# A recommender tower: rotated rows sent one step later, and replicated rows fetched from sixteen stored copies

## The chip, the cores and the metric

The kernel runs on 1 core of one Trainium2 chip. The time is that of the whole program on the device, in microseconds (us); three runs of the kernel before took 3137.16, 3149.96 and 3150.29 us, so the median is 3149.96 us.

## The reference

For each of B = 2048 samples, 39 embedding rows of 16 numbers are gathered from 39 tables. Three layers of pairwise field products follow, each contracted with its own weights, and then a small perceptron:

```python
x0 = xk = e                                   # (2048, 39, 16)
for idx, (W, b) in enumerate(params):         # W: (39, fk, 128), fk = 39, 64, 64
    z = relu(einsum('bhd,bkd,hks->bsd', x0, xk, W) + b)
    if idx != 2:
        xk = z[:, :64]; direct.append(z[:, 64:])
    else:
        direct.append(z)
z = concatenate(direct, axis=1).sum(-1)       # (2048, 256)
h = relu(concatenate([z, dense_ctx], 1) @ W_top1 + b_top1)
y = relu(h @ W_top2 + b_top2) @ W_top3
```

## The kernel before

**Tiles.** The 2048 samples are 16 tiles of 128, and the 16 numbers of an embedding are 4 groups of 4. One *step* handles one *chunk*: one tile and one group, 512 columns wide, so there are 64 steps in a row. A step is called (t, q), its chunk c = 4t + q.

**Items.** In every step VectorE (DVE) makes 24 products, the *items* of lines 86 to 98. Each multiplies rows of x0 by the feature maps of the layer before; TensorE (PE) contracts each item with weights into PSUM. The order is written by hand: items 0 to 9 are pairs 0 to 9 of layer 1; items 10 to 16 are pairs 7 to 9 of layer 2 of the chunk before (the *tail*) mixed with the four items of layer 0 of the chunk after; items 17 to 23 are pairs 0 to 6 of layer 2 (the *head*). An item of kind "whole" goes to PE in fp32. The other kinds are split into a rounded high part by ScalarE (ACT, `round_hi`) and a low part (`make_lo`), which DVE makes for kind V and GpSimd (POOL) for kind G; PE then runs three passes. A step has 5 whole pairs and 15 split ones, 6 of kind V and 9 of kind G.

**Replicated pairs.** An item of layers 1 and 2 needs two rows of x0, each spread over 64 partitions. The function `replicate` (lines 355 to 367), run by SP's queue, fetches them from the DRAM tensor x0rows: ten pairs for each chunk, each pair in two transfers to 64 partitions, 20 transfers of 256 KB, in the order 7, 8, 9, 0, ..., 6. Pairs 7 to 9 have two buffers. Pairs 0 to 6 have one, so pair j of the next chunk can be sent only when head item j has been multiplied (the wait on s_prod, L362), and it is needed again at item j of the next step. DVE waits for it on s_rep (L575).

**Rotated rows.** Layer 0 needs x0 rotated by 0 to 19 fields. `stack_copy` (L650) copies the transposed rows from PSUM to x0stack, `store_rows` (L323) stores 39 and 21 of them to x0rows, and `rotations` (L334) fetches 20 rotations into x0rot by three transfers of 39 partitions, 14 KB each. For chunk c + 2 ACT's program does the first two at item 18 (STACK_PLACE) and the third at item 23 (ROT_PLACE) of step c, as its `step` (L679) has it; the products that read x0rot are in step c + 1, from item 12 on.

**Gathers.** POOL sends the 39 gathers of a tile during four steps; ACT's `spread` (L641) copies them at item 6 of every step with q = 2. POOL holds back the next gathers in that step until after its fourth low part (GATHER_PLACE).

Each buffer of low parts is one of four, and a slot comes free when PE has used it. The prologue sends the chunks 0 and 1 from SP's queue; the last two steps send no more rotations, since there is no chunk after.

Of the kernel before, what the change touches and what calls it, by code (L numbers as in the profile page):

```python
# [37 lines left out]
S = 128  # L38
HALF = S // 2
# [3 lines left out]
CHUNK = LANES * P  # L43
CHUNKS = BT * Q
ROT = 3
ROWS0 = ROT * F
ROTATIONS = list(range((F + 1) // 2))
T0 = -(-len(ROTATIONS) // ROT)
ROWS = F + ROT * T0
T1 = (F + 1) // 2  # L50
I0 = (T0 + 1) // 2
TILES0 = [tuple(range(2 * j, min(2 * j + 2, T0))) for j in range(I0)]
I1 = T1 // 2
# [3 lines left out]
SPREAD_PLACE = 6  # L57
TRANSPOSE_PLACE = 13
STACK_PLACE = 18
ROT_PLACE = 23  # L60
DIRECT1_PLACE = 2
RELU2_PLACE = 1
MAPS1_PLACE = 5
# [15 lines left out]
F32 = mybir.dt.float32  # L79
# [70 lines left out]
def place(items, k):  # L150

    return k - len(TAIL) if items is FIRST_ITEMS else k
# [12 lines left out]


def dlrm_tower(nc, tables, ids, dense_t, ident, w0a, w0b, w1_whole, w2_whole, w_split, cin_bias, wt1, bt1,
               wt2, bt2, wt3, x0rows, logits, out):
    with ExitStack() as ctx:
        def sb(name, shape, dt=F32):  # L170
            return ctx.enter_context(nc.sbuf_tensor(name, shape, dt))
# [4 lines left out]
        def sem(name):  # L176
            return ctx.enter_context(nc.semaphore(name))
# [62 lines left out]
        s_spill = sem("s_spill")  # L240
        s_reload = sem("s_reload")
        s_store = sem("s_store")
        s_rot_start = sem("s_rot_start")
        s_rot = sem("s_rot")
        s_rep = [sem(f"s_rep{j}") for j in range(I1)]
# [37 lines left out]
        def pair(parity, j):  # L283

            return x0rep[:, j + (TWICE if parity and j >= HEAD2 else 0), :, :]
# [37 lines left out]
        def store_rows(eng, n, parity):  # L323
# [7 lines left out]
            for at_row, rows in ((0, F), (F, ROWS - F)):  # L331
                eng.dma_start(x0rows[parity, at_row:at_row + rows, :], x0stack[0:rows, :]).then_inc(s_store, 16)

        def rotations(eng, n, parity):  # L334

            eng.wait_ge(s_store, 32 * (n + 1))
            eng.nop(nofuse=True)
            if not isinstance(n, int) or n > 0:
                c = n - 2
                eng.wait_ge(s_prod, upto(c, at(c, 0, I0 - 1)))  # L340
                eng.nop(nofuse=True)

            start = isinstance(n, int) and n == 0
            groups = ((0, 2, s_rot_start), (2, T0 - 2, s_rot)) if start else ((0, T0, s_rot),)
            for first, tiles, landed in groups:
                for i in range(ROT):
                    rows = x0rows[parity, T0 * i + first:T0 * i + first + 1, :]
                    rows = bass.AP(rows.tensor, rows.offset, [[CHUNK, F], [1, tiles * CHUNK]])
                    eng.dma_start(x0rot[F * i:F * (i + 1), first:first + tiles, :].rearrange("p a n -> p (a n)"),
                                  rows).then_inc(landed, 16)  # L350

        @block.sync
        def _(sp):

            def replicate(n, parity):

                c = n - 1
                for j in list(range(HEAD2, I1)) + list(range(HEAD2)):
                    if (not isinstance(n, int) or n > 0) and (2, j) in [x[:2] for x in items_of(c)]:

                        sp.wait_ge(s_prod, upto(c, at(c, 2, j)))
                        sp.nop(nofuse=True)  # L362
                    for i in range(2):
                        rows = x0rows[parity, 4 * j + 2 * i:4 * j + 2 * i + 1, :]
                        rows = bass.AP(rows.tensor, rows.offset, [[0, HALF], [1, 2 * CHUNK]])
                        sp.dma_start(pair(parity, j)[HALF * i:HALF * (i + 1), :, :].rearrange("p b n -> p (b n)"),  # L366
                                     rows).then_inc(s_rep[j], 16)

            def spill(t):

# [28 lines left out]
                load_ids(1, i)  # L399
            sp.wait_ge(s_wlo, 1)  # L400
            store_rows(sp, 0, 0)
            rotations(sp, 0, 0)
            replicate(0, 0)
            store_rows(sp, 1, 1)
            rotations(sp, 1, 1)
            step(0, 0)
            load_ids(2, 0)
# [119 lines left out]
        def _(dve):  # L527
# [32 lines left out]
            def product(c, q, k):  # L560

                layer, j, _ = items_of(c)[k]
                out = product_of(q, c, k)
                wait_prod_free(c, k)
                if layer == 0:
                    rotate(c + 1, j, out)
                    return
                chunk, parity, maps, made = c, q % 2, maps1, s_maps1
                if layer == 2:
                    maps, made = maps2, s_maps2  # L570
                    if j >= HEAD2 and k < at(c, 2, 0):
                        chunk, parity = c - 1, (q + 1) % 2
                if j == 0:
                    dve.wait_ge(made, 2 * (c + 1))
                dve.wait_ge(s_rep[j], 32 * (chunk + 1))  # L575
                nc.vector.tensor_tensor(out, pair(parity, j), twice(maps), ALU.mult) \  # L576
                    .then_inc(s_prod, 1)

# [61 lines left out]
        def _(act):  # L640
# [9 lines left out]
            def stack_copy(n):  # L650
                act.wait_ge(s_xt, n + 1)
                wait_past(act, s_store, 32 * n)
                nc.scalar.activation(x0stack[:, :], ps_x[0:ROWS0, :], ACT.Copy).then_inc(s_stack, 1)

            def relu_maps(z, layer, rows, maps, contracted, done):
# [23 lines left out]
            def step(t, q):  # L679
                c = Q * t + q  # L680
                items = items_of(c)
                more, first = items is not LAST_ITEMS, items is FIRST_ITEMS
                ahead = more and items_of(c + 1) is not LAST_ITEMS
                head = at(c, 2, 0)
                for k, (layer, j, kind) in enumerate(items):
                    if k == head:
                        if not first:
                            act.wait_ge(s_prod, upto(c, at(c, 2, I1 - 1)))
                        relu_maps(ps_z1, 1, HALF, maps2, upto(c, I1 - 1), s_maps2)
                    if kind != WHOLE:  # L690
                        round_hi(c, q, k)
                    if k == SPREAD_PLACE and q == 2 and ahead:
                        spread(t + 1)
                    if k == place(items, STACK_PLACE) and ahead:
                        stack_copy(c + 2)
                        store_rows(act, c + 2, q % 2)
                    if k == place(items, ROT_PLACE) and ahead:
                        rotations(act, c + 2, q % 2)
                    if k == head + DIRECT1_PLACE:
                        relu_direct(ps_z1, 1, 0, q % 2, s_direct1)  # L700
                    if k == head + RELU2_PLACE and not first:
                        relu2(c - 1, (q + 1) % 2, upto(c, at(c, 2, I1 - 1)))
# [280 lines left out]
```

## Time and profile before

| | us |
|---|---|
| median of 3 runs | 3149.96 |
| the profiled execution, its own time | 3165.39 |
| its span, first to last instruction | 3163.3 |
| PE busy | 2570.1 (81%) |
| DVE busy | 2187.2 (69%) |
| POOL busy | 2131.0 (67%) |
| ACT busy | 1407.8 (45%) |
| mean granted TensorE clock | 0.908 of full speed |

The span is one profiled execution. The engines' busy times overlap, and an engine's idle time matters only on the chain that ends last. L366 is line 366 of the kernel before.

### The profile page before, as it was taken

To read this page: it belongs to the slowest core of one execution; us is meant where nothing else is said; L and a number is where in the kernel's file an instruction comes from. 1 tells how busy PE (TensorE), PEld (TensorE's weight loads), DVE (VectorE), ACT (ScalarE), POOL (GpSimd) and SP (SyncE) were. 2 spreads that over 40 slices of the span, in tenths; PEclk is the share of its full clock that TensorE was granted. 3 is DMA by queue.
4 is the path that set the end of the run, shared out by engine and by line. 5 is a ranking of instruction groups with operands and counts; after the bars stand their busy time and mean duration, and the time that the engine had idled before them with its cause. 6 is when DMAs were issued, how large, how long until landed. Compare 5 with 4: busy or idle time off the path is not lost.

```text
span 3163.3 us, 34929 instructions
## 1 busy us (share of the span) xinstructions
PE 2570.1 (81%) x8424; PEld 1622.1 (51%) x8424; DVE 2187.2 (69%) x1943; ACT 1407.8 (45%) x1571; POOL 2131.0 (67%) x1332
## 2 busy tenths in 40 slices
PE   0687887798788788788788878779778788878889
PEld 0454554455555455455555555455455555555555
DVE  0577677677677677668668667767767767766872
ACT  1353444444344354444445344444434445444444
POOL 6576676676776776677677667667667677665560
PEclk9898899898898898899899889889889889889899
DMA  3776776676676676676677677677667667667650
GB/s 87 168 161 139 154 169 141 144 174 144 142 171 145 140 170 147 143 165 153 140 162 158 139 155 164 140 149 168 143 142 172 141 149 171 144 144 165 159 129 0
DMA packets 154033, 466.03 MB, mean 147 GB/s; under 512 B 44920, under 2 KB 59384, under 8 KB 146301
## 3 DMA queue, kind: packets, MB, share of 16 engines
q1 hardware_dynamic: 119334, 348.33, 47.2%
q10 hardware_dynamic: 14632, 111.63, 17.6%
q0 software_dynamic: 19968, 5.15, 1.8%
q14 instruction: 86, 0.70, 0.1%
q8 instruction: 13, 0.21, 0.0%
HBM read 455.13 MB, written 9.84 MB: 147 GB/s over the span
## 4 chain that ended last, share of the span: by engine, by line
DMA 41%; DVE 25%; issue 12%; PE 8%; SPq 8%; DVEq 1%; ACT 0%; POOL 0%; ACTq 0%; POOLq 0%
DMA x0rep<-x0rows 41%; DVE prod L576 8%; SPq L366 7%; DVE lo L319 7%; DVE prod L556 6%; DVE ps_v L576 4%; PE ps_z L779 3%; PE ps_z L791 2%; PE ps_z L818 2%; DVEq L575 0%; DVEq L290 0%; PE maps L889 0%; PE ps_v L889 0%; PE ps_z L907 0%; PE ps_z L870 0%
## 5 line engine op out<-in xcount | busy, mean ns | idle before, releaser
L319 POOL TENSOR_TENSOR lo<-prod,hi 128x1024 fp32r<-128x1024 f32 x576 | 1375.0, 2389 | 824.6 <-ACT hi L676 777.7
L576 DVE TENSOR_TENSOR prod<-x0rep,maps 128x1024 f32<-128x1024 f32 x896 | 1066.5, 1214 | 754.0 <-DMA x0rep<-x0rows 740.3
L791 PE MATMUL ps_z<-lo,w_hi 128*128 128x512 f32 x1920 | 787.9, 499 | 451.2 <-DVE lo L319 415.7
L676 ACT ACTIVATE hi<-prod 128x1024 fp32r<-128x1024 f32 x576 | 609.4, 1058 | 1157.8 <-DVE prod L576 1141.9
L779 PE MATMUL ps_z<-prod,w_sb 128*128 128x512 f32 (+1 forms) x2176 | 1106.4, 642 | 14.9 <-DVE prod L556 14.9
L818 PE MATMUL ps_z<-hi,w_lo 128*128 128x512 f32 x1920 | 827.1, 431 | 64.9 <-ACT hi L676 63.2
L818 PE MATMUL ps_z<-hi,w_hi 128*128 128x512 f32 x1920 | 764.0, 398 | 0.0
L791 PEld LDWEIGHTS ps_z<-lo,w_hi 128*128 128x128 f32 x1920 | 376.0, 202 | 730.3 <-DVE lo L319 449.9
L447 POOL DMA_INDIRECT emb<-tbl,ids_sb x624 | 598.6, 959 | 125.8 <-issue 89.5
L779 PEld LDWEIGHTS ps_z<-prod,w_sb 128*128 128x128 f32 (+1 forms) x2176 | 449.7, 207 | 407.8 <-issue 350.0
L676 ACT ACTIVATE hi<-ps_v 128x1024 fp32r<-128x1024 f32 x384 | 393.1, 1024 | 337.0 <-DVE ps_v L576 322.5
L319 DVE TENSOR_TENSOR lo<-ps_v,hi 128x1024 fp32r<-128x1024 f32 x384 | 467.5, 1218 | 47.6 <-PE ps_z L791 24.7
L576 DVE TENSOR_TENSOR ps_v<-x0rep,maps 128x1024 f32<-128x1024 f32 x384 | 470.0, 1224 | 29.4 <-DVE lo L319 12.2
L818 PEld LDWEIGHTS ps_z<-hi,w_lo 128*128 128x128 f32 x1920 | 367.4, 191 | 189.3 <-ACT hi L676 77.9
L818 PEld LDWEIGHTS ps_z<-hi,w_hi 128*128 128x128 f32 x1920 | 366.1, 191 | 107.1 <-issue 30.1
L556 DVE TENSOR_TENSOR prod<-ps_x,x0rot 117x1024 f32<-117x1024 f32 (+1 forms) x256 | 266.2, 1081 | 62.9 <-DMA x0rot<-x0rows 62.9
L659 ACT ACTIVATE maps<-ps_z,cb_sb 64x512 f32<-64x512 f32 x256 | 166.7, 651 | 50.6 <-PE ps_z L779 44.0
L664 ACT ACTIVATE direct<-ps_z,cb_sb 64x512 f32<-64x512 f32 x128 | 86.5, 676 | 18.6 <-POOLq L471 17.0
L771 PE MATMUL ps_x<-ident_sb,emb_rot 128*117 128x128 f32 x256 | 39.9, 279 | 59.5 <-ACT emb_rot L647 59.5
L647 ACT ACTIVATE emb_rot<-emb 128x624 f32<-128x624 f32 x48 | 59.9, 1390 | 62.5 <-DMA emb<-tbl,ids_sb 62.5
L669 ACT ACTIVATE direct<-ps_z,cb_sb 128x512 f32<-128x512 f32 x64 | 43.9, 687 | 68.9 <-PE ps_z L779 37.9
L771 PEld LDWEIGHTS ps_x<-ident_sb,emb_rot 128*117 128x117 f32 x256 | 37.0, 184 | 68.3 <-issue 61.4
(54 smaller groups left out, 399.6 us busy)
## 6 DMA issues: line engine op xcount, KB each, us to landing
x0rep<-x0rows SPq DMA_DIRECT2D x1280, 256.0 KB, 5.6
x0rot<-x0rows ACTq DMA_DIRECT2D x186, 546.0 KB
emb<-tbl,ids_sb POOLq DMA_INDIRECT x624, 7.0
x0rows<-x0stack ACTq DMA_DIRECT2D x62, 78.0 KB
x0rows<-x0stack ACTq DMA_DIRECT2D x62, 42.0 KB
x0rep<-w_split SPq DMA_DIRECT2D x1, 1920.0 KB, 8.0
logits<-logit SPq DMA_DIRECT2D x15, 128.0 KB, 20.3
x0rep<-logits SPq DMA_DIRECT2D x1, 1920.0 KB, 7.8
```

The source lines that it names most:

```text
L319: op(lo[:, split_slot(q, c, k, LOS), :, :], product_of(q, c, k), hi[:, split_slot(q, c, k, HIS), :, :].bitcast(F32), ALU.subtract).then_in ...
L366: sp.dma_start(pair(parity, j)[HALF * i:HALF * (i + 1), :, :].rearrange("p b n -> p (b n)"), rows).then_inc(s_rep[j], 16)
L447: pool.indirect_dma_start(emb[:, f, :], None, tables[f][:, :], bass.IndirectOffsetOnAxis(ap=ids_sb[:, f:f + 1], axis=0)).then_inc(s_gather ...
L556: nc.vector.tensor_tensor(out[0:ROWS0, 0:tiles, :], ps_x[0:ROWS0, None, :].broadcast_to([ROWS0, tiles, CHUNK]), x0rot[0:ROWS0, 2 * j:2 * j ...
L576: nc.vector.tensor_tensor(out, pair(parity, j), twice(maps), ALU.mult) \
L659: nc.scalar.activation(maps[half:half + HALF, :], z[rows:rows + HALF, :], ACT.Relu, bias=cb_sb[rows:rows + HALF, layer:layer + 1]).then_in ...
L664: nc.scalar.activation(direct[rows:rows + HALF, parity, 0, :], z[rows:rows + HALF, :], ACT.Relu, bias=cb_sb[rows:rows + HALF, layer:layer ...
L676: nc.scalar.activation(hi[:, split_slot(q, c, k, HIS), :, :], product_of(q, c, k), ACT.Copy).then_inc(s_hi, 1)
L771: last = nc.tensor.transpose(ps_x[0:ROWS0, P * d:P * (d + 1)], emb_rot[:, LANES * q + d, :], ident_sb[:, :])
L779: last = nc.tensor.matmul(z[:, :], w[0:rows, tile, :], x[0:rows, i, :], start=first and i == 0, stop=final and i == len(tiles) - 1)
L791: last = nc.tensor.matmul(z[:, :], w_hi[:, row, i, :], lo[:, lo_slot, i, :], start=False, stop=j == I1 - 1 and i == 1)
L818: nc.tensor.matmul(z[:, :], w[:, row, i, :], hi[:, hi_slot, i, :], start=j == 0 and i == 0 and w is w_lo, stop=False)
```

## The change

ACT sends the rotated rows of chunk c + 1 at item 1 of step c (ROT_PLACE = 1), which is the step that multiplies them, and no longer at item 23 of the step before. At item 8 (COPY_PLACE) it stores rows 0 to 19 and rows 20 to 39 of x0stack eight times each to a new DRAM tensor x0dup, so that sixteen copies lie one after the other. Each replicated pair then comes by one transfer to 128 partitions: partition p reads copy p // 8. SP's `replicate` first waits until both of these stores have landed (s_dup), and `stack_copy` waits for them too before it overwrites x0stack. The rows of a pair are now 2j, 2j + 1 in the one half and 20 + 2j, 20 + 2j + 1 in the other, and the weights are laid out to fit.

```diff
-ROT_PLACE = 23
+COPY_PLACE = 8
+ROT_PLACE = 1
...
+        def store_copies(eng, parity):
+            for i in range(2):
+                eng.dma_start(x0dup[parity, COPIES * i:COPIES * (i + 1), :, :].rearrange("c r n -> r c n"),
+                              x0stack[T1 * i:T1 * (i + 1), None, :].broadcast_to([T1, COPIES, CHUNK])) \
+                    .then_inc(s_dup, 16)
...
             def replicate(n, parity):
                 c = n - 1
+                sp.wait_ge(s_dup, 32 * (n + 1))
+                sp.nop(nofuse=True)
                 for j in list(range(HEAD2, I1)) + list(range(HEAD2)):
...
-                    for i in range(2):
-                        rows = x0rows[parity, 4 * j + 2 * i:4 * j + 2 * i + 1, :]
-                        rows = bass.AP(rows.tensor, rows.offset, [[0, HALF], [1, 2 * CHUNK]])
-                        sp.dma_start(pair(parity, j)[HALF * i:HALF * (i + 1), :, :].rearrange("p b n -> p (b n)"),
-                                     rows).then_inc(s_rep[j], 16)
+                    rows = x0dup[parity, 0:1, 2 * j:2 * j + 1, :]
+                    rows = bass.AP(rows.tensor, rows.offset, [[T1 * CHUNK, 2 * COPIES], [0, HALF // COPIES],
+                                                              [1, 2 * CHUNK]])
+                    sp.dma_start(pair(parity, j).rearrange("p b n -> p (b n)"), rows).then_inc(s_rep[j], 16)
...
             def stack_copy(n):
                 act.wait_ge(s_xt, n + 1)
                 wait_past(act, s_store, 32 * n)
+                wait_past(act, s_dup, 32 * n)
...
-                    if k == place(items, ROT_PLACE) and ahead:
-                        rotations(act, c + 2, q % 2)
+                    if k == ROT_PLACE and more and not first:
+                        rotations(act, c + 1, (q + 1) % 2)
+                    if k == COPY_PLACE and more and not first:
+                        store_copies(act, (q + 1) % 2)
```

ACT's program before, around the seam of two steps (hi<-prod and hi<-ps_v are `round_hi` of kinds G and V; the first hi<-ps_v after the x0rot transfers is item 0 of the next step):

```order
L659 ACTIVATE maps1<-ps_z0,cb_sb 64x512 [waits s_used]
L659 ACTIVATE maps1<-ps_z0,cb_sb 64x512
L664 ACTIVATE direct<-ps_z0,cb_sb 64x512 [waits s_sum]
L676 ACTIVATE hi<-prod 128x1024 [waits s_used,s_prod]
L349 DMA x0rot<-x0rows 39x3584 [waits s_store,s_prod]
L349 DMA x0rot<-x0rows 39x3584 x2
L676 ACTIVATE hi<-ps_v 128x1024 [waits s_used,s_prod]
L676 ACTIVATE hi<-prod 128x1024 [waits s_used,s_prod] x2
L676 ACTIVATE hi<-ps_v 128x1024 [waits s_used,s_prod]
```

The same seam now:

```order
L676 ACTIVATE maps1<-ps_z0,cb_sb 64x512 [waits s_used]
L676 ACTIVATE maps1<-ps_z0,cb_sb 64x512
L681 ACTIVATE direct<-ps_z0,cb_sb 64x512 [waits s_sum]
L693 ACTIVATE hi<-prod 128x1024 [waits s_used,s_prod]
L693 ACTIVATE hi<-ps_v 128x1024 [waits s_used,s_prod]
L693 ACTIVATE hi<-prod 128x1024 [waits s_used,s_prod]
L359 DMA x0rot<-x0rows 39x3584 [waits s_store,s_prod]
L359 DMA x0rot<-x0rows 39x3584 x2
L693 ACTIVATE hi<-prod 128x1024 [waits s_used,s_prod] x2
L693 ACTIVATE hi<-ps_v 128x1024 [waits s_used,s_prod]
L340 DMA x0dup<-x0stack 20x8x512 x2
```

The three x0rot transfers moved behind items 0 and 1 of the next step, and two x0dup stores were added behind item 8.

SP's queue before, the first pairs of a step in the loop:

```order
L366 DMA x0rep<-x0rows 64x1024 [waits s_prod]
L366 DMA x0rep<-x0rows 64x1024
L361 REGISTER_ALU
L366 DMA x0rep<-x0rows 64x1024 [waits s_prod]
L366 DMA x0rep<-x0rows 64x1024
L361 REGISTER_ALU
```

The same place now:

```order
L373 ISA [waits s_dup]
L381 DMA x0rep<-x0dup 128x1x1024 [waits s_prod]
L373 REGISTER_ALU
L381 DMA x0rep<-x0dup 128x1x1024 [waits s_prod]
L373 REGISTER_ALU
L381 DMA x0rep<-x0dup 128x1x1024 [waits s_prod]
```

Each pair became one transfer, and a wait for the stores stands ahead of the first of a step.

## Rows read from the trace of the kernel before

**Rows 1.** Page, the chain that ended last, shares by line.

```profile
DMA x0rep<-x0rows 41%; DVE prod L576 8%; SPq L366 7%; DVE lo L319 7%; DVE prod L556 6%; DVE ps_v L576 4%; PE ps_z L779 3%; PE ps_z L791 2%; PE ps_z L818 2%; DVEq L575 0%; DVEq L290 0%; PE maps L889 0%; PE ps_v L889 0%; PE ps_z L907 0%; PE ps_z L870 0%
```

**Rows 2.** Page, costliest groups: busy, mean ns, idle before and what ended it.

```profile
L576 DVE TENSOR_TENSOR prod<-x0rep,maps 128x1024 f32<-128x1024 f32 x896 | 1066.5, 1214 | 754.0 <-DMA x0rep<-x0rows 740.3
```

**Rows 3.** Timeline, DVE, one period: start, duration, [idle before <- releaser].

```profile
1518.72 1.22 DVE L576 TENSOR_TENSOR prod<-x0rep,maps 128x1024 f32<-128x1024 f32 x1 [11.42 <-DMA x0rep<-x0rows]
...
1555.93 1.22 DVE L576 TENSOR_TENSOR prod<-x0rep,maps 128x1024 f32<-128x1024 f32 x1 [4.41 <-DMA x0rep<-x0rows]
1565.90 1.22 DVE L576 TENSOR_TENSOR prod<-x0rep,maps 128x1024 f32<-128x1024 f32 x1 [8.75 <-DMA x0rep<-x0rows]
```

**Rows 4.** Timeline, SP's queue and ACT's: transfers sent in that period; last, a spread.

```profile
1525.67 19.22 SPq L366 DMA_DIRECT2D x0rep<-x0rows  x20
...
1544.35 0.35 ACTq L349 DMA_DIRECT2D x0rot<-x0rows  x1
...
1512.28 3.73 ACT L647 ACTIVATE emb_rot<-emb 128x624 f32<-128x624 f32 x3 [3.89 <-DMA emb<-tbl,ids_sb]
```

**Rows 5.** Windows: busy PE, PEld, DVE, ACT, POOL; granted clock; DMA share; GB/s.

```profile
1544.00:1546.00 2.00, 2.00 (x8) 1.15 (x7) 1.78 (x3) 1.84 (x3) 1.75 (x1) 1.00 1.05 248
...
1560.00:1562.00 2.00, 0.22 (x1) 0.00 (x0) 0.00 (x0) 0.00 (x0) 2.00 (x1) 1.00 0.93 147
...
3046.00:3048.00 2.00, 2.00 (x7) 0.96 (x6) 2.00 (x3) 0.31 (x1) 1.75 (x2) 1.00 1.01 225
...
3079.00:3080.00 1.00, 1.00 (x4) 0.38 (x2) 1.00 (x2) 0.90 (x2) 1.00 (x2) 1.00 1.02 430
...
3085.00:3163.30 78.30, 75.50 (x238) 39.42 (x236) 16.49 (x20) 32.56 (x49) 5.09 (x4) 1.00 0.00 0
```

**Rows 6.** Timeline, DVE, where the last rotations have been sent already.

```profile
3017.13 1.22 DVE L576 TENSOR_TENSOR prod<-x0rep,maps 128x1024 f32<-128x1024 f32 x1 [8.85 <-DMA x0rep<-x0rows]
...
3026.31 1.22 DVE L556 TENSOR_TENSOR prod<-ps_x,x0rot 117x1024 f32<-117x1024 f32 x1
...
3042.86 1.23 DVE L576 TENSOR_TENSOR ps_v<-x0rep,maps 128x1024 f32<-128x1024 f32 x1
...
3052.02 1.22 DVE L576 TENSOR_TENSOR prod<-x0rep,maps 128x1024 f32<-128x1024 f32 x1 [0.94 <-DMA x0rep<-x0rows]
```

**Rows 7.** Timeline, PE, back to back (the profile counts an fp32 matmul twice).

```profile
3034.91 4.46 PE L779 MATMUL ps_z<-prod,w_sb 117*128 117x512 f32 x10
...
3039.44 0.39 PE L818 MATMUL ps_z<-hi,w_hi 128*128 128x512 f32 x1
...
3043.71 0.39 PE L818 MATMUL ps_z<-hi,w_lo 128*128 128x512 f32 x1
...
3045.58 0.63 PE L791 MATMUL ps_z<-lo,w_hi 128*128 128x512 f32 x2
```

**Rows 8.** Timeline, POOL: gathers, low parts, lane sums.

```profile
1501.70 0.96 POOL L447 DMA_INDIRECT emb<-tbl,ids_sb  x1 [0.16 <-issue]
...
1523.45 2.36 POOL L319 TENSOR_TENSOR lo<-prod,hi 128x1024 fp32r<-128x1024 f32 x1 [12.50 <-ACT hi L676]
...
1528.18 2.39 POOL L319 TENSOR_TENSOR lo<-prod,hi 128x1024 fp32r<-128x1024 f32 x1
...
1541.25 1.31 POOL L465 TENSOR_TENSOR lanesum<-lanesum,direct 128x512 f32<-128x512 f32 x1
...
1544.25 2.39 POOL L319 TENSOR_TENSOR lo<-prod,hi 128x1024 fp32r<-128x1024 f32 x1 [0.32 <-POOL lanesum L468]
```

**Rows 9.** Tile x0rep: duration min/median/max, first and last start.

```profile
L576 DVE TENSOR_TENSOR ps_v<-x0rep,maps x384: 1218/1222/1230, 88.1 to 3077.6; 128x1024 f32<-128x1024 f32 x192
```

**Rows 10.** Page, DMA issues: count, KB each, median us to landing.

```profile
x0rep<-x0rows SPq DMA_DIRECT2D x1280, 256.0 KB, 5.6
x0rot<-x0rows ACTq DMA_DIRECT2D x186, 546.0 KB
...
logits<-logit SPq DMA_DIRECT2D x15, 128.0 KB, 20.3
```

More of the change, by code:

```diff
@@ L45 @@
 ROT = 3
+COPIES = 8
 ROWS0 = ROT * F
@@ L167, in dlrm_tower @@
 def dlrm_tower(nc, tables, ids, dense_t, ident, w0a, w0b, w1_whole, w2_whole, w_split, cin_bias, wt1, bt1,
-               wt2, bt2, wt3, x0rows, logits, out):
+               wt2, bt2, wt3, x0rows, x0dup, logits, out):
     with ExitStack() as ctx:
@@ L242, in dlrm_tower @@
         s_store = sem("s_store")
+        s_dup = sem("s_dup")
         s_rot_start = sem("s_rot_start")
@@ L362, in replicate @@
                         sp.nop(nofuse=True)
-                    for i in range(2):
-                        rows = x0rows[parity, 4 * j + 2 * i:4 * j + 2 * i + 1, :]
-                        rows = bass.AP(rows.tensor, rows.offset, [[0, HALF], [1, 2 * CHUNK]])
-                        sp.dma_start(pair(parity, j)[HALF * i:HALF * (i + 1), :, :].rearrange("p b n -> p (b n)"),
-                                     rows).then_inc(s_rep[j], 16)
+                    elif n == 1:
+                        sp.wait_ge(s_rep[j], 16)
+                        sp.nop(nofuse=True)
+                    rows = x0dup[parity, 0:1, 2 * j:2 * j + 1, :]
+                    rows = bass.AP(rows.tensor, rows.offset, [[T1 * CHUNK, 2 * COPIES], [0, HALF // COPIES],
+                                                              [1, 2 * CHUNK]])
+                    sp.dma_start(pair(parity, j).rearrange("p b n -> p (b n)"), rows).then_inc(s_rep[j], 16)
             def spill(t):
@@ L401, in _ @@
             store_rows(sp, 0, 0)
+            store_copies(sp, 0)
             rotations(sp, 0, 0)
@@ L404, in _ @@
             store_rows(sp, 1, 1)
+            store_copies(sp, 1)
             rotations(sp, 1, 1)
@@ L574, in product @@
                     dve.wait_ge(made, 2 * (c + 1))
-                dve.wait_ge(s_rep[j], 32 * (chunk + 1))
+                dve.wait_ge(s_rep[j], 16 * (chunk + 1))
                 nc.vector.tensor_tensor(out, pair(parity, j), twice(maps), ALU.mult) \
@@ L938, in pairs @@
         full[:F] = w
-        by_half = full.reshape(I1, 2, 2, HALF, S).transpose(0, 2, 1, 3, 4)
+        by_half = full.reshape(2, I1, 2, HALF, S).transpose(1, 2, 0, 3, 4)
         return np.ascontiguousarray(by_half.reshape(T1, P, S).transpose(1, 0, 2))
@@ L977 @@
     x0rows = nc.dram_tensor("x0rows", (2, ROWS, CHUNK), F32, kind="Internal").ap()
+    x0dup = nc.dram_tensor("x0dup", (2, 2 * COPIES, T1, CHUNK), F32, kind="Internal").ap()
     logits = nc.dram_tensor("logits", (P, 2, P * (BT - 1)), F32, kind="Internal").ap()
-    dlrm_tower(nc, tbl_aps, x0rows=x0rows, logits=logits, out=out, **aps)
+    dlrm_tower(nc, tbl_aps, x0rows=x0rows, x0dup=x0dup, logits=logits, out=out, **aps)
     arrays.update(tables)
```

## The prediction

> **What bounds the kernel now.** I read the chain of waits first: 41% of the span is DVE waiting for replicated pairs [rows 1]. The groups say how much idle time that is: 740.3 us ahead of DVE's products [rows 2]. Then one period in the timeline of DVE [rows 3]. From item 6 of one step (1518.72) to item 6 of the next (1565.90) it takes 47.2 us, and DVE waits for a pair twice, 4.41 us ahead of item 5 and 8.75 us ahead of item 6: 13.2 us in each period. The steps run from the first product at 88.1 [rows 9] to 3085 [rows 5], so a step is 2996.9 / 64 = 46.8 us; the rest is a lead-in of 88.1 and an end of 78.3.
>
> Why are pairs 5 and 6 late? SP sends twenty transfers from 1525.67 on, and ACT its rotated rows from 1544.35 on [rows 4], just when the last head pairs are in flight. Before they meet, the engines are all busy at 248 GB/s; while they share them, a window shows 147 [rows 5]. The trace holds a trial of its own: after the last rotations have been sent, one more step of pairs comes without them. There item 6 follows item 6 after 3052.02 - 3017.13 = 34.9 us, and its wait is 0.94 us instead of 8.75 [rows 6]. So the collision, and not the pairs alone, makes the wait.
>
> **What a step costs without the waits.** DVE: 34.9 - 0.9 = 34.0 us.
>
> PE: eight high passes from 3043.71 to 3045.58 are 1.87, so 0.234 each; ten fp32 passes and one high pass from 3034.91 to 3039.44 are 4.53, so (4.53 - 0.23) / 10 = 0.43 each [rows 7]. A step has 15 split items of 6 passes (90 x 0.234 = 21.1), 17 whole matmuls that count twice (34 x 0.43 = 14.6) and four narrow transposes (a quarter of the columns, 0.4): 36.1 us. That is at the high clock, 2.4 GHz, which PE keeps when it is fed: the last 78.3 us show 75.5 busy at a granted 1.00 [rows 5].
>
> POOL: a low part and two gathers are 4.73 us (1523.45 to 1528.18), a low part 2.39, so a gather is 1.17; the lane sums take 3.0 (1541.25 to 1544.25) [rows 8]. Nine low parts (21.5), 39 / 4 gathers (11.4) and the sums: 35.9 us. POOL and PE are the next bound, two microseconds above DVE.
>
> The spread adds to POOL. Its last gather of a tile ends at 1502.66 [rows 8] and the spread starts only at 1512.28, held by that landing, and lasts 3.73 [rows 4]. Until the next high part, of about 1.1 us, POOL is 14.4 us away from work that needs it, with three low parts (7.2) to do meanwhile. That leaves up to 7.2 us idle every four steps, 1.8 per step. I take 1.5, near that row, for a landing in a slightly less loaded system; the low end, none at all, leaves PE's 36.1. **Step: 35.9 + 1.5 = 37.4 us.**
>
> **The change part by part.**
>
> *Rotations to item 1.* The three transfers (3 x 546 KB, 1.68 MB [rows 10]) are issued after items 0 and 1, about 2.7 us into the step, when the head pairs have mostly landed. They are needed at item 12. From item 0 (3042.86) to item 6 without its wait (about 3050.9) it is 8.0, and from item 6 (3017.13) to item 12 (3026.31) 9.2 [rows 6]: 17.2 us after the step's start, so 14.5 after the issue. At 225 GB/s [rows 5] they move in 7.5; a 256 KB transfer lands after 5.6 of which 1.2 are its movement [rows 10], so I add 4.4: 11.9. Margin 2.6. The upper bound is how long they could have hung in the old collision, 1544.35 to 1565.90 [rows 3, 4], 21.5. I take 12, since few pairs now compete. Cost: nothing, hidden by the ten items ahead.
>
> *Store of copies.* Two transfers, 640 KB, behind item 8, some 12.7 us into the step, on ACT's queue behind the rotations. ACT's own issue time of under 1 us is hidden: it idles over half the time. Landing: 0.65 MB at 225 GB/s is 2.9, plus 4.4, so 7.3 as the low end; the high end is the only store with a landing, 128 KB in 20.3 us [rows 10]. I take 7.3, because that store was of short pieces beside twenty pairs and this one meets an emptier stretch. So s_dup comes 20.0 us into the step. The Trainium skill speaks against this part ("DMA: Bandwidth & Descriptors", on why a DMA increments its semaphore by 16): a transfer is spread over the largest number of engines, at most 16, that divides the slowest dimension, so 20 rows would use 10 engines. By that the store would move in 4.7 us instead of 2.9; no row here shows the number of engines, and the sum keeps 7.3.
>
> *What queues behind the new wait.* SP's pairs 7, 8, 9 now start at 20.0, not at item 10 (about 16). Behind them the head pairs can start when their items are made, from about 24.6 on. Ten pairs and a landing must be through when item 6 is due, 37.4 + 8.0 = 45.4: (45.4 - 20.0 - 4.4) / 10 = 2.1 us a pair, that is 524 KB in 2.1 us, 250 GB/s. This is the number on which the forecast turns.
>
> *One transfer to 128 partitions.* Low end: the old rate, 225 GB/s with all engines busy. High end: 430 GB/s, which the reload of the logits shows, the only large 128-partition load late in the program [rows 5]. I take over 300, because the new transfer is like the second in shape and like the first only in reading rows repeatedly. So the pairs are in time and cost nothing. The Trainium skill ("SBUF — State Buffer", on the DMA port swizzle) says that 64 neighbouring partitions reach only half of the ports. The trace agrees, with 225 against 430; by it alone a pair would take 1.2 us in place of 2.3, and the sum would stay, since PE and POOL set the step. Half the issues on SP go too (20 to 10 a step), but SP is mostly waiting for head items.
>
> *Bytes.* A step moves 5.2 MB of pairs, 1.7 of rotations, 0.65 of copies: at 225 GB/s 34 us, just inside 37.4; at 430, 18.
>
> *Prologue.* Two stores of copies stand ahead of SP's first transfers: about 4 us.
>
> **Sum.** 88.1 + 64 x 37.4 + 78.3 + 4 = 2564 us of span, plus the 2.1 us by which the profiled execution's own time exceeds its span: 2566. That execution took 3165.39, the median of the runs is 3149.96, 0.5% less; so 2566 x 0.995 = **2555 us**, 19% below.
>
> **The rivals.**
>
> *Pairs or rotations a little late.* Should the pairs keep 225 GB/s, ten take 23.3 and item 6 is late by 20.0 + 23.3 + 4.4 - 45.4 = 2.3: a step of 39.7. Should the rotations need the 21.5 of the old collision, they are 7.0 late at item 12; DVE has 37.4 - 34.0 = 3.4 to spare, so a step of 41.0. Times 2700 to 2785. For it: sixteen engines read rows repeatedly as before, and the margin is small. Against: the step at the end of the trace, which at the old rate waited 0.94.
>
> *The collision only moves.* Rotations sent at 2.7 us still meet pairs 4 to 6, or meet the copies and then the tail pairs, and one wait like that ahead of item 6 stays: 34.0 + 8.75 = 42.8 us, 64 x 42.8 + 176, less 0.5%: 2900 us. For it: 147 GB/s where both were in flight [rows 5]. Against: pair 6 is issued about 4 us before the rotations are.
>
> *Slower: the copies land late.* SP works in order, so a late s_dup holds all ten pairs, and then the rotations run into the last of them. If the stores take the 20.3 us of the logits row, s_dup comes at 33.0, at the old rate the pairs are through at 33.0 + 27.7 = 60.7, and the period becomes 60.7 - 8.0 = 52.7 us, 3530 us in all. It decides from a landing of 14.4 us on at the old rate (12.7 + 14.4 + 27.7 - 8.0 = 46.8, today's step). For it: that row. Against: a third of it needs the old rate as well, and a step that waits leaves the engines empty.
>
> *No change:* the pairs' waits return in another place to the same length; only if the engines, at 34 us of work, were the bound already. The step without rotations excludes nearly all of it.
>
> **How the numbers follow.** Forecast 0.57; a little late 0.23; the collision moves 0.13; slower 0.04; no change 0.03. The low end of the range is PE alone with no idle time: 64 x 36.1 + 176, less 0.5%, 2475, so 2470. The high end takes in the late cases and stops short of the moved collision: 2810. That leaves out 0.2. A difference of 0.5% (16 us) is about what a measurement of this kernel can tell from none. Faster by more: 0.57 + 0.23 + 0.13 = 0.93; same 0.03; slower 0.04.
>
> **What would show it.** Right: DVE's wait for x0rep falls from 740 us to under 100; PE is busy for over 90% of the span, with a granted clock near 1.00; POOL or ACT's spread ends most of what idle time is left; DMA share falls to some six tenths, with windows above 300 GB/s in the head. Wrong: waits for x0rot ahead of the first rotated product in every step (rotations late); SP waiting on stores with the tail pairs sent past item 16 (copies late); windows with pairs alone still at 225 GB/s at a full share (no gain from 128 partitions); a DVE wait of 8 us at item 6 (collision moved).

## The result, and the profile after

| | us |
|---|---|
| the kernel before, median of 4 runs beside it | 3150.12 |
| the changed kernel, median of 4 runs | 2863.68 (2841.06 to 2883.08) |
| ratio, with its 95% interval | 0.9097 (0.9023 to 0.9171) |
| the profiled execution, its own time | 2857.32 |
| its span | 2855.5 |
| mean granted TensorE clock | 0.967 of full speed |

The kernel is 9% faster. The forecast was 2555 us in a range from 2470 to 2810: the sign was right, the size half of what was forecast, and the time lies above the range.

These rows of the page of the changed kernel are the engines' busy times, and then the chain, the costliest DVE group and the issues of pairs, which answer to [rows 1], [rows 2] and [rows 10]. The line of a group gives busy time, mean ns, idle time before and what ended it; a line of issues gives the count, KB each and the median to landing.

```profile
PE 2501.9 (88%) x8424; PEld 1569.7 (55%) x8424; DVE 2190.1 (77%) x1943; ACT 1411.0 (49%) x1571; POOL 2135.2 (75%) x1332
...
DMA x0rep<-x0dup 35%; DVE prod L592 11%; DVE lo L322 7%; DVE ps_v L592 7%; DVE prod L572 7%; PE ps_z L798 3%; PE ps_z L837 2%; PE ps_z L810 2%; DMA emb<-tbl,ids_sb 1%; POOL lo L322 1%; ACT hi L693 1%; DVEq L591 1%; DVEq L293 0%; PE maps L908 0%; PE ps_v L908 0%
...
L592 DVE TENSOR_TENSOR prod<-x0rep,maps 128x1024 f32<-128x1024 f32 x896 | 1067.2, 1212 | 408.7 <-DMA x0rep<-x0dup 405.1
...
x0rep<-x0dup SPq DMA_DIRECT2D x640, 512.0 KB, 7.7
```

Pairs still hold the chain: their transfers make up 35% of it, against 41%. That share is not DVE's waiting time. DVE's idle time ahead of its products fell by 335 us, from 740.3 (23% of the span) to 405.1 (14%), and the time by 286; PE is busy 88% of the span, not over 90%.

The waits by engine and line (total us, times, longest) tell which parts of the change came out as planned.

```profile
DVE prod L592 <- DMA x0rep<-x0dup: 405.1, 125, 8.9
...
DVE prod L572 <- DMA x0rot<-x0rows: 67.9, 3, 50.8
```

The rotations are late three times in all, 50.8 us of it once; sent in the step that uses them, they land in time. The pairs are late 125 times, about twice a step.

One period of the changed kernel, in DVE's timeline (start, duration, idle time before and its releaser). The row at 1499.26 is item 0 of a step, 1507.66 its item 5, 1516.18 its item 6; 1542.09 is item 0 of the next step and 1555.76 item 6 there.

```profile
1499.26 1.23 DVE L592 TENSOR_TENSOR ps_v<-x0rep,maps 128x1024 f32<-128x1024 f32 x1 [0.21 <-DVE lo L322]
...
1507.66 1.22 DVE L592 TENSOR_TENSOR prod<-x0rep,maps 128x1024 f32<-128x1024 f32 x1 [0.84 <-DMA x0rep<-x0dup]
1516.18 1.22 DVE L592 TENSOR_TENSOR prod<-x0rep,maps 128x1024 f32<-128x1024 f32 x1 [7.30 <-DMA x0rep<-x0dup]
...
1542.09 1.23 DVE L592 TENSOR_TENSOR ps_v<-x0rep,maps 128x1024 f32<-128x1024 f32 x1 [0.21 <-DVE lo L322]
...
1555.76 1.22 DVE L592 TENSOR_TENSOR prod<-x0rep,maps 128x1024 f32<-128x1024 f32 x1 [5.04 <-DMA x0rep<-x0dup]
```

The wait ahead of item 6 is still there (7.30 and 5.04 us, against 8.75 in [rows 3]); only that ahead of item 5 has gone, from 4.41 to 0.84. What ACT and SP send in the same stretch (rows of a transfer give its start, issue time and count):

```profile
1501.83 1.15 ACTq L359 DMA_DIRECT2D x0rot<-x0rows  x3
1520.84 0.70 ACTq L340 DMA_DIRECT2D x0dup<-x0stack  x2
...
1527.48 13.86 SPq L381 DMA_DIRECT2D x0rep<-x0dup  x10
...
1544.66 1.15 ACTq L359 DMA_DIRECT2D x0rot<-x0rows  x3
...
1560.42 0.70 ACTq L340 DMA_DIRECT2D x0dup<-x0stack  x2
```

Read these two fences together, and a ring shows. ACT sends the copies behind its rounding of item 8, and item 8 stands behind item 6 in DVE's order, which waits for pair 6. So the copies leave 4.7 us after item 6 (1516.18 to 1520.84), SP's first pair goes 6.6 us after that (1527.48), ten pairs later item 6 of the next step is released 28.3 us on (1555.76), and 4.7 us after that the next copies leave (1560.42). The sum, 39.6 us, is this period. It does not show that the ring is what makes the step long: 28.3 us of it are ten pairs at the rate they get, with the rotations among the last of them, and the experiments below part these. DVE's steps take 41.96 us in the mean: from the first product at 91.6 to the start of the end part at 2777, divided by 64.

The windows of the changed kernel (length, then busy PE, PEld, DVE, ACT, POOL; granted clock, DMA share, GB/s) show what the pairs get.

```profile
1512.00:1514.00 2.00, 0.86 (x4) 0.41 (x3) 0.00 (x0) 0.00 (x0) 1.84 (x2) 1.00 0.81 190
...
1516.00:1518.00 2.00, 0.00 (x0) 0.00 (x0) 1.82 (x2) 0.00 (x0) 1.84 (x2) 0.85 0.28 65
1518.00:1520.00 2.00, 1.41 (x3) 1.16 (x4) 2.00 (x3) 0.30 (x1) 0.34 (x1) 0.50 0.07 17
...
1522.00:1524.00 2.00, 2.00 (x5) 1.13 (x4) 2.00 (x2) 0.91 (x1) 1.85 (x2) 0.50 0.61 122
1524.00:1526.00 2.00, 2.00 (x10) 1.61 (x9) 1.97 (x3) 0.66 (x2) 1.98 (x2) 0.94 0.60 144
...
1536.00:1538.00 2.00, 2.00 (x6) 0.85 (x5) 2.00 (x3) 1.62 (x3) 1.86 (x2) 1.00 1.05 246
...
1546.00:1548.00 2.00, 2.00 (x7) 0.96 (x6) 2.00 (x3) 0.13 (x1) 1.82 (x3) 1.00 1.03 250
...
1552.00:1554.00 2.00, 2.00 (x7) 0.99 (x6) 0.00 (x0) 0.00 (x0) 1.99 (x2) 1.00 0.91 148
...
1556.00:1558.00 2.00, 1.56 (x7) 0.94 (x5) 2.00 (x2) 1.60 (x2) 0.00 (x0) 1.00 0.79 187
```

Pairs alone move at 246 GB/s with the engines' share full, which is the old rate of [rows 5], not the 430 that one transfer to 128 partitions was hoped to reach. With rotations in flight beside the last pairs the rate is 148, as before the change (147).

The single packets of this trace say what that low rate is made of. Of the 148 GB/s from 1552 on, 136 are the rotations' and 10 the pairs': almost all the pairs have been moved, and what is left are the last packets of the last pair. From 1550 to 1554, 21 pair packets of 4 KB start and 45 rotation packets of 14 KB. A pair packet takes 0.265 us and a rotation packet 1.05 us (medians of the run), so a pair packet that stands behind one of the long ones loses four times its own length. Item 6 needs the whole pair and, as these packets suggest, waits for its stragglers. From 1556 on the rotations are alone, at 187 GB/s.

After item 6 the DMA engines stand almost empty (17 GB/s at 1518), since SP waits for the copies. In that window PE runs at the lower level of its clock, granted 0.50 (1.2 GHz); in the wait ahead of item 6 it had been busy for only 0.86 of the 2 us from 1512 on, and not at all from 1516 to 1518. The stores of the copies, from 1522 to 1526, hold 0.61 and 0.60 of the engines.

The Trainium skill ("SBUF — State Buffer", "Can I just issue two DMAs to hit both halves?") says that the only way to reach all sixteen ports is one transfer that spans all 128 partitions. Such a transfer is sent here and moves at 246 GB/s, so in this case to span 128 partitions is not enough, which the page does not claim either; by its figure of about 436 a pair would move in an estimated 1.2 us, where these windows give 524 KB / 246 = 2.1. What this transfer lacks is the subject of the second group of experiments.

### The profile page after: what moved, and what is told of

Same layout as the page of the kernel before. It is cut to its first block, busy times and chain, and to the rows that moved or that the text cites. A ratio compares the mean times of both kernels' runs of the same rounds, so it can differ in the third digit from the quotient of the medians.

```text
span 2855.5 us, 34554 instructions
## 1 busy us (share of the span) xinstructions
PE 2501.9 (88%) x8424; PEld 1569.7 (55%) x8424; DVE 2190.1 (77%) x1943; ACT 1411.0 (49%) x1571; POOL 2135.2 (75%) x1332
## 4 chain that ended last, share of the span: by engine, by line
DMA 36%; DVE 32%; issue 14%; PE 9%; DVEq 2%; POOL 1%; ACT 1%; ACTq 0%; SPq 0%; POOLq 0%
DMA x0rep<-x0dup 35%; DVE prod L592 11%; DVE lo L322 7%; DVE ps_v L592 7%; DVE prod L572 7%; PE ps_z L798 3%; PE ps_z L837 2%; PE ps_z L810 2%; DMA emb<-tbl,ids_sb 1%; POOL lo L322 1%; ACT hi L693 1%; DVEq L591 1%; DVEq L293 0%; PE maps L908 0%; PE ps_v L908 0%
## 5 line engine op out<-in xcount | busy, mean ns | idle before, releaser
L592 DVE TENSOR_TENSOR prod<-x0rep,maps 128x1024 f32<-128x1024 f32 x896 | 1067.2, 1212 | 408.7 <-DMA x0rep<-x0dup 405.1
L798 PE MATMUL ps_z<-prod,w_sb 128*128 128x512 f32 (+1 forms) x2176 | 1053.8, 615 | 18.4 <-DVE prod L572 18.4
L810 PE MATMUL ps_z<-lo,w_hi 128*128 128x512 f32 x1920 | 753.8, 479 | 247.5 <-DVE lo L322 173.2
L810 PEld LDWEIGHTS ps_z<-lo,w_hi 128*128 128x128 f32 x1920 | 355.5, 194 | 530.6 <-DVE lo L322 212.0
L798 PEld LDWEIGHTS ps_z<-prod,w_sb 128*128 128x128 f32 (+1 forms) x2176 | 427.8, 197 | 388.5 <-issue 333.3
L572 DVE TENSOR_TENSOR prod<-ps_x,x0rot 117x1024 f32<-117x1024 f32 (+1 forms) x256 | 266.1, 1080 | 67.9 <-DMA x0rot<-x0rows 67.9
```

The costliest lines, as they stand in the source:

```text
L572: nc.vector.tensor_tensor(out[0:ROWS0, 0:tiles, :], ps_x[0:ROWS0, None, :].broadcast_to([ROWS0, tiles, CHUNK]), x0rot[0:ROWS0, 2 * j:2 * j ...
L798: last = nc.tensor.matmul(z[:, :], w[0:rows, tile, :], x[0:rows, i, :], start=first and i == 0, stop=final and i == len(tiles) - 1)
L810: last = nc.tensor.matmul(z[:, :], w_hi[:, row, i, :], lo[:, lo_slot, i, :], start=False, stop=j == I1 - 1 and i == 1)
```

## The experiments

Each ratio is that to the kernel before, run beside it on the same chip, with its 95% interval. The wait is DVE's for pairs ahead of products, in one profile. The medians come from different sets of runs: the kernel before took 3150.12 beside the change and 3161.79 to 3165.04 beside the others, so differences of medians across the table carry up to 0.5%, some 15 us.

| kernel | us | ratio | wait for pairs |
|---|---|---|---|
| the change | 2863.68 | 0.9097 (0.9023 to 0.9171) | 405.1 |
| rot_only | 2667.79 | 0.8433 (0.8408 to 0.8458) | 195.8 |
| copies_only | 3037.3 | 0.9601 (0.9582 to 0.9621) | 570.2 |
| copies_early | 2891.63 | 0.9108 (0.9053 to 0.9163) | 458.2 |
| same_row | 2578.52 | one run, beside 3165.04 | 0 |
| same_row_16x8 | 2914.51 | 0.9224 (0.9167 to 0.9282) | 469.6 |
| no_copies | 2766.08 | 0.8755 (0.8713 to 0.8796) | 321.9 |
| copies_elsewhere | 2765.19 | 0.8752 (0.8715 to 0.8788) | 342.1 |
| rot_at3 | 2593.83 | 0.8212 (0.8191 to 0.8234) | 76.0 |
| change_at3 | 2648.05 | 0.8359 (0.8344 to 0.8374) | 141.2 |
| no_copies_at3 | 2622.51 | 0.8286 (0.8269 to 0.8302) | 111.7 |

The theory to be tried was that the source's shape, sixteen rows read eight times each, keeps the pairs at the old rate, and that the wait for the copies then closes the ring. Its rivals: that reading a DRAM row many times over is what is slow, whatever the shape; that the traffic of the copies is the cost; that the collision with the rotations alone is.

### The halves of the change, apart

**rot_only** is the kernel before with the move of the rotations and nothing else.

```diff
-ROT_PLACE = 23
+ROT_PLACE = 1
...
-                    if k == place(items, ROT_PLACE) and ahead:
-                        rotations(act, c + 2, q % 2)
+                    if k == ROT_PLACE and more and not first:
+                        rotations(act, c + 1, (q + 1) % 2)
```

> The kernel before with only the rotations moved to item 1 of the step that uses them; pairs still come by two transfers to 64 partitions from x0rows, and there are no copies. Theory 1 (the moved rotations made the whole gain, the one transfer to 128 partitions is not faster, and the wait for the copies gives part of the gain back): faster than the change, 2560 to 2700 us, with SP's first pair sent about item 10 and a wait for pairs under 200 us in all. Theory 2 (the single transfer is what gained): close to the kernel before, 3000 to 3150 us, with the wait of 8 us at item 6 still there.

**copies_only** is the changed kernel with ROT_PLACE back at 23.

```diff
-ROT_PLACE = 1
+ROT_PLACE = 23
...
-                    if k == ROT_PLACE and more and not first:
-                        rotations(act, c + 1, (q + 1) % 2)
+                    if k == place(items, ROT_PLACE) and ahead:
+                        rotations(act, c + 2, q % 2)
```

> The change with the rotations put back to item 23 of the step before; copies and single transfers stay. Theory 1: no gain over the kernel before, and a loss by the late start of the pairs, 3150 to 3400 us. Theory 2: most of the gain is kept, 2850 to 2950 us.

The costliest DVE group of rot_only, as in [rows 2]:

```profile
L576 DVE TENSOR_TENSOR prod<-x0rep,maps 128x1024 f32<-128x1024 f32 x896 | 1066.4, 1214 | 205.5 <-DMA x0rep<-x0rows 195.8 <-PE ps_z L791 9.1
```

The move alone gives 15.7% where the whole change gives 9.0%; the copies with their single transfer give 4.0% when they come alone, and take some 200 us back (2863.68 - 2667.79 = 196; by the ratios 6.6% of the time before, 210) when they come on top of the move. In copies_only SP waits for the copies 1842.7 us in all, longest 33.2; its 3037.3 us lie between the ranges of both theories.

### The rate, and what sets it

**same_row** sends each pair from one row 128 times; **same_row_16x8** reads the same addresses, with the sixteen and eight of the change kept as dimensions of step 0. The two differ in the shape of the source alone.

```diff
-                    rows = bass.AP(rows.tensor, rows.offset, [[T1 * CHUNK, 2 * COPIES], [0, HALF // COPIES],
-                                                              [1, 2 * CHUNK]])
+                    rows = bass.AP(rows.tensor, rows.offset, [[0, P], [1, 2 * CHUNK]])
```

> The change with each pair read by a source of 128 rows at step 0, so that both halves get the rows of the first half (the products of the second half use the wrong rows); copies, waits and places stay. Theory P (with sixteen source rows each engine fills eight neighbouring partitions, two engines share a port in step, and 128 rows on both sides spread them over the ports): windows of pairs alone rise from 250 to 400 GB/s, and 2560 to 2680 us. Theory Q (reading rows repeatedly is what is slow): windows stay at 250 GB/s, 2820 to 2900 us.

```diff
-                    rows = bass.AP(rows.tensor, rows.offset, [[T1 * CHUNK, 2 * COPIES], [0, HALF // COPIES],
+                    rows = bass.AP(rows.tensor, rows.offset, [[0, 2 * COPIES], [0, HALF // COPIES],
```

> The run same_row once more (both halves get the first half's rows, so the second half multiplies the wrong ones), with the source of each pair written as 16 x 8 rows at step 0 in place of 128 rows at step 0: the same addresses are read, only the shape of the source differs. Theory P1 (the shape of the source decides how the 128 partitions are dealt to the engines): windows of pairs alone fall back to about 250 GB/s, and the time to 2820 to 2900 us. Theory P2 (what was fast is that all engines read one row instead of sixteen copies): 400 GB/s and about 2580 us, as in same_row.

Windows with pairs in flight, same_row (columns as above):

```profile
1560.00:1562.00 2.00, 2.00 (x8) 1.29 (x8) 1.78 (x3) 0.60 (x1) 1.92 (x2) 1.00 1.04 420
1562.00:1564.00 2.00, 2.00 (x9) 1.30 (x8) 2.00 (x2) 1.60 (x2) 1.68 (x2) 1.00 1.03 414
```

The same of same_row_16x8:

```profile
1514.00:1516.00 2.00, 2.00 (x6) 0.80 (x6) 2.00 (x2) 1.16 (x3) 2.00 (x1) 1.00 1.06 235
1524.00:1526.00 2.00, 2.00 (x7) 1.00 (x6) 2.00 (x3) 0.33 (x1) 1.98 (x2) 1.00 1.02 244
```

And the costliest DVE group of either, first same_row, then same_row_16x8:

```profile
L591 DVE TENSOR_TENSOR prod<-x0rep,maps 128x1024 f32<-128x1024 f32 x896 | 1060.4, 1213 | 0.0
```

```profile
L592 DVE TENSOR_TENSOR prod<-x0rep,maps 128x1024 f32<-128x1024 f32 x896 | 1068.1, 1214 | 471.5 <-DMA x0rep<-x0dup 469.6
```

Over the whole run, the page's row of SP's queue (packets, MB, share of the time of 16 engines), same_row first; 336 of these 350 MB are pairs:

```profile
q1 hardware_dynamic: 109774, 349.60, 38.9%
```

```profile
q1 hardware_dynamic: 109774, 349.60, 50.7%
```

This is the clearest pair of the study. From the same DRAM addresses to the same 128 partitions, a source written as one dimension of 128 moves at 414 to 420 GB/s, and one written as 16 by 8 at 235 to 244, in both cases with the DMA engines' share full; the times are 2579 and 2915, the latter just above the range of the theory that it bears out. The two windows of same_row are the fastest of its stretch; with stores beside the pairs, one shows 318. Over the whole run the same packets took 38.9% of 2576.7 us, which is 349 GB/s, against 50.7% of 2926.0, 236 GB/s, and the median pair packet took 0.159 us against 0.278. So reading a row many times is not what is slow, and the sixteen copies in DRAM bring little (the change has them, with the same 16 by 8, at 0.9097 against 0.9224): the shape of the source decides. The share says that all engines worked in either case; by what they were held in the 16 by 8 form (which partitions each of them writes, for instance) no row shows. The Trainium skill ("DMA: Bandwidth & Descriptors", on why a DMA increments its semaphore by 16) has the number of engines as the largest up to 16 that divides the slowest dimension of both sides, which is 16 for both forms; the full shares agree, and by that rule the number of engines is not what differs.

same_row also has the copies' wait in place, with rotations at item 1, and DVE never waits for a pair ahead of these products. At that rate neither the ring nor the rotations' meeting with the last pairs holds DVE.

### The copies: traffic or wait

**no_copies** leaves out the stores of copies in the loop, SP's wait for them and that of `stack_copy`; **copies_elsewhere** stores them to a part of x0dup that is not read, and SP does not wait but once, at the end of the program.

```diff
-                sp.wait_ge(s_dup, 32 * (n + 1))
+                sp.wait_ge(s_dup, 32 * (min(n, 1) + 1) if isinstance(n, int) else 64)
...
-                    if k == COPY_PLACE and more and not first:
-                        store_copies(act, (q + 1) % 2)
```

> The change without the stores of copies and without the waits for them from chunk 2 on; the pairs still come by one transfer from x0dup, which keeps the rows of chunks 0 and 1, so later products use old rows. Theory A (copies cost by their traffic or by the late start of the pairs, and the single transfers are as fast as the pairs of transfers): about the time of rot_only, 2630 to 2700 us. Theory B (the single transfer of 512 KB is itself worse than two of 256 KB): 2800 us or more.

```diff
-                sp.wait_ge(s_dup, 32 * (n + 1))
+                sp.wait_ge(s_dup, 32 * (min(n, 1) + 1) if isinstance(n, int) else 64)
...
-                        store_copies(act, (q + 1) % 2)
+                        store_copies(act, 2 + (q + 1) % 2)
...
-    x0dup = nc.dram_tensor("x0dup", (2, 2 * COPIES, T1, CHUNK), F32, kind="Internal").ap()
+    x0dup = nc.dram_tensor("x0dup", (4, 2 * COPIES, T1, CHUNK), F32, kind="Internal").ap()
```

> As no_copies, but the copies are still stored at item 8, to a part of the DRAM tensor that no pair reads, and SP does not wait for them; later products use old rows. It parts the two costs of the copies. Theory W (the wait: pairs 7 to 9 start late): about the time of no_copies, 2630 to 2700 us. Theory T (the traffic: 41 MB more through the engines): 2750 to 2870 us.

With the traffic and without the wait the time is 2765, without both 2766: storing 640 KB a step costs nothing that these runs can tell. The wait costs the rest, 2863.68 - 2766.08 = 98 us, 1.5 us a step (by the ratios 3.4%, 108 us). That is its price with the rotations at item 1; with them at item 3 it is 2648.05 - 2622.51 = 26 us (next group). Both times are above the 2630 to 2700 us that were expected without the wait: something else is left, and the next group shows that most of it is the rotations.

**copies_early** keeps the change and stores the copies right behind the rows, at item 18 of the step before.

```diff
                         store_rows(act, c + 2, q % 2)
+                        store_copies(act, q % 2)
...
-                    if k == COPY_PLACE and more and not first:
-                        store_copies(act, (q + 1) % 2)
```

> The change with the copies stored right after the rows at item 18 of the step before, instead of behind item 8 of the step. Theory A (a ring of waits sets the step: item 6 waits for pair 6, item 8 sends the copies, 6.6 us to land, ten pairs at some 250 GB/s, item 6 again): the ring is cut, SP's first pair goes at about item 10, waits for pairs fall from 428 to under 150 us, 2580 to 2700 us. Theory B (the engines cannot move the bytes faster): the waits stay, 2820 to 2870 us.

The wait of SP's queue for the copies, in the changed kernel and in copies_early:

```profile
SPq L369 <- DMA x0dup<-x0stack: 1660.1, 63, 32.8
```

```profile
SPq L369 <- DMA x0dup<-x0stack: 609.1, 63, 13.0
```

One item 6 of copies_early, and SP's ten pairs behind it:

```profile
1516.44 1.22 DVE L592 TENSOR_TENSOR prod<-x0rep,maps 128x1024 f32<-128x1024 f32 x1 [6.58 <-DMA x0rep<-x0dup]
1523.39 18.22 SPq L381 DMA_DIRECT2D x0rep<-x0dup  x10
```

The wait went down by 1051 us in all, and the time did not follow: 0.9108 against 0.9097. DVE's wait for pairs, which was to fall under 150 us, is 458.2. So the theory that the ring sets the step is not borne out. The first pair is sent 7.0 us behind item 6 instead of 11.3, but the ten take 18.22 us to issue where they took 13.86, and DVE waits 6.58 us at its item 6 all the same. The rotations at item 1 meet more of the pairs than before: when their first packet starts, some 90 of a step's 1280 pair packets have still to start, against 28 in the changed kernel (medians of the steps). What the copies beside the head pairs add to that, these runs do not part.

### The place of the rotations

**rot_at3** is rot_only with ROT_PLACE = 3, **change_at3** the whole change with ROT_PLACE = 3, and **no_copies_at3** is no_copies with that. Each edit, on its own kernel, is one line:

```diff
-ROT_PLACE = 1
+ROT_PLACE = 3
```

> rot_only with the rotations behind item 3 instead of item 1, about 3.4 us later. Theory A (rotations still meet the last head pairs at item 1): the wait for pairs falls under 100 us and the step nears the 37 us of PE and POOL, 2580 to 2640 us. Theory B (then they land too late for item 12): waits for x0rot appear in every step, and 2670 to 2800 us.

> The whole change, with the rotations behind item 3 instead of item 1. Theory A (most of what the change leaves is the last head pairs meeting the rotations, and the copies hurt only by making the pairs later): the wait for pairs falls from 428 us to about 200, 2640 to 2740 us. Theory B (the late start of the pairs behind the copies sets the step by itself, whatever the rotations do): the waits stay over 350 us, 2800 us or more.

> no_copies (pairs by one transfer, no stores of copies and no waits for them, later products use old rows) with the rotations behind item 3. Theory A (what no_copies had over rot_only is a harder collision of the last pair with the rotations): as rot_at3, 2580 to 2620 us. Theory B (the single transfer costs by itself): again some 100 us over rot_at3, 2680 to 2720 us.

The waits of rot_at3 on transfers, and its busy times:

```profile
PE 2419.1 (94%) x8424; PEld 1551.4 (60%) x8424; DVE 2190.1 (85%) x1943; ACT 1403.9 (54%) x1571; POOL 2134.8 (83%) x1332
...
DVE prod L556 <- DMA x0rot<-x0rows: 159.5, 65, 46.8
...
DVE prod L576 <- DMA x0rep<-x0rows: 76.0, 87, 1.6
```

The same waits of change_at3:

```profile
DVE prod L592 <- DMA x0rep<-x0dup: 141.2, 128, 2.9
DVE prod L572 <- DMA x0rot<-x0rows: 113.1, 42, 49.9
```

Two items later is worth 74 us without the copies (2667.79 to 2593.83) and 216 with them (2863.68 to 2648.05). The longest wait for a pair falls from 7.7 to 1.6 and from 8.9 to 2.9 us. The price is seen too: rot_at3 now waits for rotations in most steps, 159.5 us over 65 waits of which the longest single one is 46.8, so some 1.8 us each for the others. With the last pairs out of the way there is little left to take: PE is busy 94% of the span.

The packets of the traces show what the delay does. When the rotations' first packet starts, the median step has this many pair packets still to start: 28 in the change and 12 in change_at3; 12 in rot_only and 8 in rot_at3; 40 in no_copies and 25 in no_copies_at3. The last of them ends 5.1, 0.8, 1.9, 0.8, 5.6 and 1.8 us later. no_copies_at3, at 2622.51 us, is just above the lower of its two ranges and 29 us above rot_at3, so the single transfer costs about 1% once the rotations are out of its way.

**rot_at3 is the best version**, 0.8212 of the kernel before against 0.9097 for the change: the old pairs in two transfers of 64 partitions, no copies, rotations after item 3.

## Why the prediction was wrong

- **The cause of the old wait** was read rightly: the collision of rotations and last head pairs. Moved alone, the rotations take DVE's waits for pairs from the 740.3 us of [rows 2] to 195.8, and 15.7% off the time. So the sign was no luck. The 41% of [rows 1] was misread as DVE's waiting, which is 23% of the span, but no term uses it. Two slips are too small to matter: item 6 without its wait is 3051.08, not 3050.9, and 2566 x 0.995 is 2553, not 2555.
- **"Rotations to item 1": the landing was right, "Cost: nothing" was not.** They land in time; of 67.9 us of waiting, 50.8 came at once and there were three waits in all. But the term stood at nothing because the head pairs "have mostly landed" when the rotations go, and mostly is not enough: item 6 waits for the last packets of pair 6. At the rate that the pairs got, this cost 216 us: change_at3, with the rotations two items later and all else alike, takes 2648.05.
- **"Store of copies": the landing came out near by luck, and its start was wrong.** From issue to SP's first pair it took 6.6 us, with 7.3 forecast as 2.9 of movement and 4.4 besides. In the packets the movement took 5.3 us (1521.63 to 1526.94) and the rest 1.3, so two errors cancelled. The share of 0.61 and 0.60 fits the ten engines of sixteen that the prediction held against itself and did not use. And "some 12.7 us into the step" became 21.6 (1520.84 - 1499.26), since item 8 stands behind the waiting item 6. SP's pairs start 28.2 us into the step, not 20.0.
- **"One transfer to 128 partitions": this is the step that failed first.** I took over 300 GB/s and measured 246 to 250, so the pairs were not "in time" and did not "cost nothing": DVE waits 405.1 us for them. The text had set the point from which this decides at 250 GB/s, and the rate came out at it. The reason given, that the transfer is like the reload in shape and unlike it only in reading rows repeatedly, had the wrong side of the likeness: same_row reads one row 128 times at 414 to 420, and what differs is the source of 16 by 8. Why that shape is slow, no run shows. With that rate alone put right the kernel takes 2578.52 (same_row, one run); with the rotations' term alone put right, 2648.05. Both are within the range, so the miss took both errors together: a rate that leaves the pairs late, and rotations that meet the last of them.
- **The rival "a little late"** priced the old rate at a step of 39.7, with the copies' start held at 20.0. It lacked that the start moves: once item 6 waits, the copies leave later, and so do the next ten pairs. The ten pairs themselves took 28.3 us, where 27.7 had been worked out for the old rate.
- **The rival "the collision only moves"** came nearest: 2900 us by a wait of 8.75 us at item 6; the waits are 7.30 and 5.04 in the two steps shown, the mean step 41.96 instead of 42.8. Its counter-argument, that pair 6 is issued about 4 us ahead of the rotations, held: SP has issued the last pair by 1541.34, and the rotations go at 1544.66. But issued is not landed. change_at3 bears its mechanism out: with the rotations later, DVE's wait for pairs is 141.2 us.
- **The floor of 37.4 us a step was right, and so was the prologue's 4 us** (the first product starts at 91.6 instead of 88.1). In same_row, where pairs are never late, the first product starts at 90.8 and the last product of a kind V item at 2490.9; with the 7 us that follow it before the end part (2769.8 to 2777 in the changed kernel) this is (2498 - 90.8) / 64 = 37.6. The run took 2578.52 where 2555 was forecast for pairs in time. rot_at3, with a rotation that waits a little, took 2593.83.
- **The chances:** 0.93 for faster was borne out; the range stopped short of the moved collision, and that was the case that came.

Shown by runs: that the source's shape sets the rate, that the traffic of the copies is free and the wait for them costs 98 us with the rotations at item 1 and 26 at item 3, and that the meeting of rotations and last pairs is worth 216 us in the change. Not shown: by what the shape slows the transfer; and why no_copies at item 1 is 98 us above rot_only (2766.08 to 2667.79) when it moves the same bytes in half as many transfers at nearly the same rate; at item 3 the difference is 29 us (2622.51 to 2593.83), so most of it belongs to the collision. The rotations meet 40 pair packets in no_copies and 12 in rot_only, but why more are left with one transfer of 512 KB than with two of 256 stays open.

## What to carry to other kernels

Place a large transfer by when the last small one that is needed soon has landed, not by its own deadline alone: two items of delay were worth 3 to 8% here. Where waits form a ring, add up its parts, but do not take the sum for the cause: here the largest part of the ring was itself a slow transfer, and to start the ring earlier gained nothing (copies_early), while the same wait cost 98 or 26 us by where the rotations stood. And where a rate rests on the shape of a transfer, take it from a transfer of that shape on both its sides, source and destination.

## What the runs showed of the hardware that was not expected

A transfer of 512 KB to 128 partitions ran at 414 to 420 GB/s with its source written as one dimension of 128 rows and at 235 to 244 with the same addresses written as 16 by 8, the DMA engines' share being full in both (349 and 236 GB/s over the whole run). A full share is thus no sign that a transfer moves at the rate the engines can reach.

Where the rotations, in packets of 14 KB, are in flight beside the last pairs, in packets of 4 KB, the low rate is not two streams that slow each other: of 148 GB/s, 136 were the rotations'. What is held are the last few pair packets, each of 0.265 us, among rotation packets of 1.05 us. In the changed kernel 28 of a step's 1280 pair packets were left when the rotations' first packet started, and the last of them ended 5.1 us later; in rot_only 12 were left, and it was 1.9 us.
